# Two tiles dense, five tiles sorted by expert into 17 row blocks, the last tile dense: the expert layer of a one-layer attention and mixture-of-experts kernel

## The diff under test

Tiles 0 and 1 still meet all 8 experts (16 products, `dense_job`). For tiles 2 to 6 the kernel counts, on the chip, the place of each token in the list of each of its two experts (`choose`, `places`, `place`), and GpSimd scatters the normalised rows with indirect DMAs into a DRAM tensor `sorted_rows` with 1024 rows for each expert. A block of 128 sorted rows is loaded, transposed, split, multiplied with one expert's weights and stored back to the place that it came from (`load_block`, `turn_block`, `block_hi`, `block_lo`, `expert_block`, `halve`, `store_block`). There are 17 blocks: the first of each expert in a fixed order, then 9 whose row and expert are read from a table into registers (`table`, `value_load`). Tile 7 is multiplied with all 8 experts last, while GpSimd gathers the two result rows of each token of tiles 2 to 6 and VectorE adds them (`combine`).

The split weights of all 8 experts stay in SBUF, loaded after the buffers of the attention come free; three of them are split by GpSimd. The logits are plain float32 matmuls with 8 columns. The last output projection is first added to `yacc` by VectorE (`add_last`) and then scaled into the token rows, which replaces the scaling and the addition that ScalarE and GpSimd did. The loop of the attention stops two heads earlier, its last two heads follow outside, and each phase in the loop also writes 384 zero rows to `sorted_rows`.

```diff
...
-LAST = HEADS + 2
 FIRST = 4
+PEELED = HEADS - 2
+REGION = TOKENS
+DENSE = 2
+ENDING = TILES - 1
+SPARSE = ENDING - DENSE
+JOBS = DENSE * EXPERTS
+BLOCKS = TOP_K * SPARSE + EXPERTS - 1
+FIXED = EXPERTS
+MOVED = BLOCKS - FIXED
+TAIL = JOBS + BLOCKS
+BLANK = 3
...
+                    if g.reg is not None:
+                        row = g.times(BLANK * P, -FIRST * BLANK * P)
+                        sp.dma_start(sorted_rows[bass.ds(row, BLANK * P), :], blank).then_inc(blanked, 16)
...
+
+                j = b % 3
+                if b >= FIXED:
+                    rows[b] = sp.value_load(row_of[0:1, b - FIXED:b - FIXED + 1], min_val=0, max_val=ROWS - P)
+                    e = sp.value_load(expert_of[0:1, b - FIXED:b - FIXED + 1], min_val=0, max_val=EXPERTS - 1)
+                else:
+                    rows[b], e = WALK[b] * REGION, WALK[b]
+                if b >= 3:
+                    sp.wait_ge(bt_done, b - 2)
+                sp.dma_start(xblk[j][:, :], sorted_rows[bass.ds(rows[b], P), :]).then_inc(xblk_in[j], 16)
+                load_bias(EXPERTS + b, e)
+
+            def store_block(b):
+
+                n = JOBS + b
+                sp.wait_ge(relu_ready, n + 1)
+                sp.dma_start(sorted_rows[bass.ds(rows[b], P), :], y[n % 4]).then_inc(y_sent[n % 4], 16)
+
+            for i in range(1, 5):
+                load_expert(i)
+            load_bias(0, WALK[0])
+            for i in range(5, EXPERTS):
+                load_expert(i)
+            for k in range(1, EXPERTS):
+                load_bias(k, WALK[k])
+            sp.wait_ge(scattered, 16 * TOP_K * SPARSE)
+            for b in range(3):
+                load_block(b)
+            for b in range(BLOCKS):
+                if b == FIXED - 3:
+                    sp.wait_ge(table_ready, 2)
+                if b + 3 < BLOCKS:
+                    load_block(b + 3)
+                elif b + 3 - BLOCKS < EXPERTS:
+                    load_bias(EXPERTS + b + 3, WALK[b + 3 - BLOCKS])
+                store_block(b)
+                if b == 3:
+                    for t in range(DENSE):
+                        sp.wait_ge(f_added, JOBS - DENSE + t + 1)
+                        sp.dma_start(out[t * P:(t + 1) * P, :], xs[:, t, :]).then_inc(out_sent, 16)
+            for i in range(3, EXPERTS):
+                load_bias(EXPERTS + BLOCKS + i, WALK[i])
+            for t in range(DENSE, ENDING):
+                sp.wait_ge(combined, 2 * (t - DENSE) + 2)
                 sp.dma_start(out[t * P:(t + 1) * P, :], xs[:, t, :]).then_inc(out_sent, 16)
+            sp.wait_ge(tail_added, EXPERTS)
+            sp.dma_start(out[ENDING * P:TOKENS, :], xs[:, ENDING, :]).then_inc(out_sent, 16)
             sp.wait_ge(out_sent, 16 * TILES)
 
 
@@ -282,6 +407,9 @@
                                     base=0, pattern=[[-1, P]], channel_multiplier=1).then_inc(ident_made, 1)
             nc.gpsimd.memset(ones[:, :], 1.0).then_inc(zeroed, 1)
             nc.gpsimd.memset(sqacc[:, :], 0.0).then_inc(zeroed, 1)
+            pool.wait_ge(zeroed, 1)
+            nc.gpsimd.affine_select(out=before_me[:, :], in_=ones[:, :], compare_op=ALU.is_gt, fill=0.0,
+                                    base=0, pattern=[[1, P]], channel_multiplier=-1).then_inc(consts_made, 1)
             for c in range(HC):
                 pool.wait_ge(w_hi[0], c + 1)
                 nc.gpsimd.tensor_tensor(wl[0][:, c, :], raw[0][:, c, :], wh[0][:, c, :].bitcast(F32),
@@ -320,27 +448,61 @@
             with loop(mybir.EngineType.Pool) as r:
...
+                need(pool, f_added, n - DENSE + 1)
+                nc.gpsimd.tensor_tensor(xs[:, t, :], xs[:, t, :], y[n % 4], ALU.add).then_inc(f_added, 1)
+
+            def scatter(m):
+
+                pool.wait_ge(idx_ready, m)
+                for t in range(m * G2, min((m + 1) * G2, ENDING)):
+                    for k in range(TOP_K):
+                        nc.gpsimd.indirect_dma_start(
+                            sorted_rows[:, :], bass.IndirectOffsetOnAxis(ap=idx[:, t, k:k + 1], axis=0),
+                            yacc[:, t, :], None).then_inc(scattered, 16)
+
+            expert_lo(2)
+            add_expert(0)
+            add_expert(1)
+            expert_lo(4)
+            add_expert(2)
+            add_expert(3)
+            pool.wait_ge(blanked, 16 * (PEELED - FIRST))
+            scatter(1)
+            add_expert(4)
+            add_expert(5)
+            expert_lo(6)
+            add_expert(6)
+            add_expert(7)
+            scatter(2)
+            for n in range(8, 11):
+                add_expert(n)
+            scatter(3)
+            for n in range(11, JOBS):
+                add_expert(n)
+
+            for j in range(4):
+                pool.wait_ge(y_sent[j], 16 * len([b for b in range(BLOCKS) if (JOBS + b) % 4 == j]))
+            for t in range(DENSE, ENDING):
+                if TOP_K * (t - DENSE) >= len(landed):
+                    pool.wait_ge(combined, TOP_K * (t - DENSE - len(landed) // TOP_K + 1))
+                for k in range(TOP_K):
+                    nc.gpsimd.indirect_dma_start(landed[(TOP_K * (t - DENSE) + k) % len(landed)], None, sorted_rows[:, :],
+                                                 bass.IndirectOffsetOnAxis(ap=idx[:, t, k:k + 1], axis=0),
+                                                 ).then_inc(gathered[t], 16)
...
+            def halve(b):
+
+                n = JOBS + b
+                act.wait_ge(z_ready, n + 1)
+                if b < 4:
+                    act.wait_ge(f_added, n - 3)
+                else:
+                    act.wait_ge(y_sent[n % 4], 16 * (b // 4))
+                nc.scalar.activation(y[n % 4], z[n % 2][:, :], ACT.Relu, scale=1.0 / TOP_K).then_inc(relu_ready, 1)
...
+            def add_last(t):
+
+                dve.wait_ge(y_done, TILES * (HEADS // 2 - 1) + t + 1)
+                nc.vector.tensor_tensor(yacc[:, t, :], yacc[:, t, :], ps_out[t % 4][:, :], ALU.add).then_inc(y_added, 1)
+
+            def x2(t):
+
+                dve.wait_ge(y_added, TILES * (HEADS // 2 - 1) + t + 1)
+                link(nc.vector.scalar_tensor_tensor(xs[:, t, :], yacc[:, t, :], rs[:, t:t + 1], xs[:, t, :],
+                                                    ALU.mult, ALU.add))
+
...
+            def block_lo(b):
+
+                dve.wait_ge(bh_ready, DENSE + b + 1)
+                nc.vector.tensor_tensor(bl[2 + b % 2][:, :, :], ps_o[b % 2][:, :].rearrange("p (c i) -> p c i", i=P),
+                                        bh[2 + b % 2][:, :, :].bitcast(F32), ALU.subtract).then_inc(bl_ready, 1)
...
+            split_expert(1)
+            add_last(0)
+            add_last(1)
...
+            link(nc.vector.tensor_scalar(rs[:, :], rs[:, :], 0.5, None, ALU.mult))
+            moments(0)
+            add_last(2)
+            normalised(0)
+            for t in range(3, 6):
+                add_last(t)
+            for t in range(DENSE):
+                tile_lo(t)
+            moments(1)
             choose(0)
-            for t in range(2, 5):
-                add_bias(0, t)
-                w_lo_expert(1, t - 2)
+            normalised(1)
+            add_bias(0)
+            add_bias(1)
+            add_last(6)
+            add_last(7)
+            split_expert(3)
+            add_bias(2)
+            add_bias(3)
+            moments(2)
             choose(1)
-            w_lo_expert(1, HC - 1)
-            for t in range(5, TILES):
-                add_bias(0, t)
-
-
-            for e in range(1, EXPERTS):
-                for t in range(TILES):
-                    if t % 2 == 1 and e + 1 < EXPERTS:
-                        w_lo_expert(e + 1, t // 2)
-                    add_bias(e, t)
+            normalised(2)
+            place(1)
+            for n in range(4, 8):
+                add_bias(n)
+            moments(3)
+            choose(2)
+            normalised(3)
+            place(2)
+            split_expert(5)
+            for n in range(8, 11):
+                add_bias(n)
+            choose(3)
+            add_bias(11)
+            place(3)
+            split_expert(7)
+            add_bias(12)
+            add_bias(13)
+            table()
+            block_lo(0)
+            add_bias(14)
+            block_lo(1)
...
+            def combine(t):
+
+                dve.wait_ge(gathered[t], 16 * TOP_K)
+                for k in range(TOP_K):
+                    nc.vector.tensor_tensor(xs[:, t, :], xs[:, t, :], landed[(TOP_K * (t - DENSE) + k) % len(landed)],
+                                            ALU.add).then_inc(combined, 1)
+                    if k + 1 < TOP_K:
+                        dve.wait_ge(combined, 2 * (t - DENSE) + k + 1)
+
+            for i in range(EXPERTS):
+                add_bias(TAIL + i)
+                if i >= 1:
+                    add_tail(i - 1)
+                if i >= 3:
+                    combine(DENSE + i - 3)
+            add_tail(EXPERTS - 1)
 
...
+            def places(m):
+
```

(332 more changed lines are left out.)

405 lines of the change are left out of this document (232 added, 173 removed).

## What the kernel has to compute

```python
x = x + attention(layernorm(x))          # 32 heads of 128, decay per head, gate, output projection
h = layernorm(x)
logits = h @ W_gate + b_gate             # [1024, 8]
_, top_idx = top_k(logits, 2)
y_all = relu(einsum('sd,edh->seh', h, W_e) + b_e)     # 8 experts of 512 x 512
x = x + take_along_axis(y_all, top_idx).mean(over the two)
```

## Where the time went without the edit

| | before |
|---|---|
| time, median of 3 runs | 1378.31 us (1376.97 to 1378.35) |
| the profiled execution's span | 1375.4 us |
| TensorE busy | 1340.6 us (97%) |
| VectorE busy | 521.5 us (38%) |
| ScalarE busy | 479.9 us (35%) |
| GpSimd busy | 293.2 us (21%) |
| DMA | 63.11 MB, mean 46 GB/s |
| chain that ended last | TensorE 82%, issue 8%, GpSimd 7%, VectorE 1% |

### One profiled run, no edit

The page is one execution under the profiler, slowest core; times in us unless marked ns, Lnnn a source line. Parts: engine busy times, 40 slices in busy tenths (PEclk is TensorE's granted clock), DMA queues, the critical chain, the costliest instruction groups (busy, mean ns, idle before and its releaser), DMA issues.

```text
span 1375.4 us, 21522 instructions
## 1 busy us (share of the span) xinstructions
PE 1340.6 (97%) x7664; PEld 1161.8 (84%) x7664; DVE 521.5 (38%) x1078; ACT 479.9 (35%) x972; POOL 293.2 (21%) x218
## 2 busy tenths in 40 slices
PE   5999999999999999999999999999999997899998
PEld 4898888888888888888889898989898986678886
DVE  6233333333333333434343424243433336743332
ACT  3333333333333333333333333323333334433332
POOL 3111111111111111111111111111111113344444
PEclk9999999999999999999999999999999999999999
DMA  4111111111111111110101111111111112012111
GB/s 185 39 43 43 43 42 42 42 42 42 42 42 42 42 42 42 41 34 26 35 33 42 42 42 42 42 42 42 42 42 42 42 42 85 0 39 77 40 45 62
DMA packets 16988, 63.11 MB, mean 46 GB/s; under 512 B 1728, under 2 KB 5824, under 8 KB 12608
## 3 DMA queue, kind: packets, MB, share of 16 engines
q1 hardware_dynamic: 16960, 62.74, 13.0%
HBM read 60.64 MB, written 2.10 MB: 46 GB/s over the span
## 4 chain that ended last, share of the span: by engine, by line
PE 82%; issue 8%; POOL 7%; DVE 1%; ACT 0%; DMA 0%; POOLq 0%; SPq 0%; ACTq 0%; DVEq 0%
PE ps_proj L738 13%; PE ps_proj L740 13%; PE ps_proj L739 13%; PE ps_vo L738 9%; PE ps_vo L739 9%; PE ps_vo L740 9%; POOL xs L343 6%; PE ps_o L816 4%; PE ps_s L768 4%; PE ps_o L821 4%; PE ps_kv L811 3%; PE ps_t L766 2%; POOL xs L334 1%; POOL yacc L331 1%; DMA xs<-x 0%
## 5 line engine op out<-in xcount | busy, mean ns | idle before, releaser
L738 PE MATMUL ps_proj<-xl,wh 128*128 128x512 f32 x768 | 324.5, 423 | 1.9 <-DVE xl L558 1.9
L740 PE MATMUL ps_proj<-xh,wl 128*128 128x512 f32 x768 | 302.4, 394 | 0.0
L739 PE MATMUL ps_proj<-xh,wh 128*128 128x512 f32 x768 | 300.1, 391 | 0.0
L389 ACT ACTIVATE kn<-ps_t,cst 128x128 f32<-128x128 f32 x252 | 92.8, 368 | 516.8 <-PE ps_t L766 516.7
L601 DVE TENSOR_TENSOR pm<-ps_s,cst 128x128 f32<-128x128 f32 x252 | 73.4, 291 | 374.3 <-PE ps_s L768 374.3
L298 POOL TENSOR_TENSOR sqacc<-sqacc,sq 128x512 f32<-128x512 f32 x64 | 82.7, 1293 | 537.0 <-ACT sq L373 537.0
L310 POOL TENSOR_TENSOR qdT<-qT,cst 128x512 f32<-128x512 f32 x64 | 97.5, 1524 | 404.1 <-ACT qT L421 216.9
L738 PE MATMUL ps_vo<-wl,xh 128*128 128x256 f32 (+1 forms) x576 | 181.0, 314 | 2.5 <-DVE wl L563 2.5
L740 PEld LDWEIGHTS ps_proj<-xh,wl 128*128 128x128 f32 x768 | 144.5, 188 | 34.2
L740 PE MATMUL ps_vo<-wh,xl 128*128 128x256 f32 (+1 forms) x576 | 171.2, 297 | 0.0
L739 PE MATMUL ps_vo<-wh,xh 128*128 128x256 f32 (+1 forms) x576 | 170.7, 296 | 0.0
(11 more groups left out here) (120 smaller groups left out, 2045.0 us busy)
## 6 DMA issues: line engine op xcount, KB each, us to landing
raw<-weights SPq DMA_DIRECT2D x34, 1280.0 KB, 5.8
raw<-experts SPq DMA_DIRECT2D x7, 1024.0 KB, 6.7
cst<-head_consts SPq DMA_DIRECT2D x32, 129.5 KB, 2.1
xs<-x SPq DMA_DIRECT2D x8, 256.0 KB, 5.6
v<-b_exp SPq DMA_DIRECT2D x8, 256.0 KB, 3.5
out<-xs SPq DMA_DIRECT2D x8, 256.0 KB, 2.0
qT<-w_gate SPq DMA_DIRECT2D x1, 256.0 KB
tri_sb<-tri SPq DMA_DIRECT2D x1, 32.0 KB
```

The lines of the kernel that those rows point to most:

```text
L389: nc.scalar.activation(kn[:, :], pst[:, 0:HD], ACT.Copy, scale=cst[prev][:, KD:KD + 1]).then_inc(kn_ready, 1)
L738: nc.tensor.matmul(ps, stat[0], mov[1], start=first, stop=False)
L739: nc.tensor.matmul(ps, stat[0], mov[0], start=False, stop=False)
L740: return nc.tensor.matmul(ps, stat[1], mov[0], start=False, stop=last)
```

## A guess before measuring

TensorE was taken to bound the expert stage. Its gain of 52 us, plus 8 for an earlier start, less 14 (dense stage) and 8 (block stage), gave 38 us gained: 1340 us, between 1322 and 1361 us.

## On the chip

Change in run time: -1.7%.

| | before | after |
|---|---|---|
| time, median of 4 runs | 1378.15 us (1376.97 to 1378.35) | 1355.01 us (1353.71 to 1355.34) |
| the profiled execution's span | 1375.4 us | 1353.2 us |

The ratio is 0.9833, with a 95% interval of 0.9819 to 0.9847: faster by 23.1 us or 1.7%. The forecast was 1340 us, 38 us faster; the time lies inside the range given, and the gain is three fifths of the one forecast.

The account below looks back on a forecast made before the run.

Parts of the forecast that it names:

- transposes: Block stage: 18 more sets of four transposes come back on TensorE, 0.66 us each or a little less, 10 us.
- The products are what the stage is made of: Expert stage: TensorE runs products 2.72 us apart without idle time; leaving 41 of 64 takes 62.6 us off.
- An earlier start: Change-over to the experts: ScalarE and GpSimd lose work, so the first product should start some 8 us sooner.
- The dense stage: 16 dense products share their time with VectorE work estimated at 62 us; that and gaps around the scatter cost 14 us.
- The small matmuls: Expert stage: 24 full-width logit matmuls go, about 5 us; small logit and place matmuls come back, estimated 5 us.
- The clock: Where TensorE idles, the clock falls to 0.84; this was taken to lie within the other charges.
- The block stage: 17 blocks wait for loads issued after earlier stores, plus register loads; charged 0.5 us each, 8 us.
- The gathers hide under the last eight products: Tile 7's stage: gathering the result rows should fit under the last eight products, 22 us.
- The attention stays as it is: Attention loop: no change in time, because the zero rows use idle queues.
- The way to be slower: Block gaps keep TensorE at the lower clock: 5.1 us a product, 98 us more, about 1438 us; slower given 0.05.

## Looking back

### Why the gain came, and why it was smaller than forecast

The main cause of the faster kernel is the work left out: 41 instead of 64 products of a tile with an expert, each 2.72 us of TensorE from its start to the start of the next, and TensorE bounds that stage (it was busy 186.7 of 191.0 us there before). That is 62.6 us. The main cause of the gain being 23.1 us and not 62.6 is that TensorE now stands or does other things for much longer: between the first and the last product it spent 60.6 us on anything but products (172.1 less 41 x 2.72), against 17.2 us before (191.3 less 64 x 2.72), 43.4 us more. About half of this, 21.1 us, came in the stage of the 16 dense products (38.3 less 17.2), and 22.2 us in the stage of the 17 blocks. Together with a first product 5.4 us earlier (1173.06 instead of 1178.41 us) and an end 2.3 us longer, that makes up the whole difference of the spans: 62.6 - 43.4 + 5.4 - 2.3 = 22.3, measured 22.2 us. This is an account of two traces; no kernel with a part of the change was run, so its terms are not shown one by one by experiment.

The 43.4 us by kind, in us. The time of a matmul is taken from its start to the start of the next one, with idle time apart; "slower products" is what the products took beyond 2.72 us each.

| | before | after | more | forecast |
|---|---|---|---|---|
| TensorE idle | 4.3 | 25.2 | 20.9 | 22 for both: 14 in the dense stage, 8 in the block stage |
| slower products | 4.6 | 12.4 | 7.8 | (in the 22) |
| logits, place matmuls | 6.5 | 10.3 | 3.8 | 0: 5 less and 5 more |
| transposes | 1.8 | 12.7 | 10.9 | 10 |

**The products are what the stage is made of: held.** In the last stage eight products took 21.9 us, the forecast pace to the tenth.

**An earlier start, 8 us forecast because ScalarE and GpSimd lose work before the experts: missed in size, 2.9 us.** The first product came 5.4 us earlier, but 2.4 us of that were there already when the last output projection began (its first matmul and the first product, before and after):

```profile
1152.53 0.50 PE L738 MATMUL ps_vo<-wl,gh 128*128 128x512 f32 x1
1178.41 0.64 PE L738 MATMUL ps_vo<-wl,xh 128*128 128x512 f32 x1
...
1150.08 0.48 PE L1094 MATMUL ps_vo<-wl,gh 128*128 128x512 f32 x1
1173.06 0.39 PE L1094 MATMUL ps_vo<-el,bh 128*128 128x512 f32 x1
```

The way between the two took 23.0 instead of 25.9 us. ScalarE and GpSimd did lose the scaling and adding of `yacc`. But GpSimd now splits expert 2 from 1157.94 us on, for 4.98 us, and in just that time three tiny operations of VectorE's chain for the scale of the rows took 1.2 us each instead of 0.17 us, and an addition behind them 1.70 instead of 0.75 us: 4.1 us on the path to the first normalised tile. TensorE's longest wait, 6.7 us, was ended by an output addition that stands behind this chain in VectorE's list. The Trainium skill, page "SBUF — State Buffer", section "SBUF: two separate sides", says that VectorE and GpSimd share one pair of ports, which an instruction of either holds to its end while the other waits, and that of VectorE's instructions this concerns those in a two-port mode and, beside a GpSimd instruction that reads SBUF, those with two inputs in SBUF. The trace agrees for the operations here: each of the three tiny ones ended 0.02 to 0.03 us after one of GpSimd's operations of 1.3 us, and one with an operand in PSUM stayed at 0.16 us. That it was the splits and not something else at that time is not shown by an experiment.

**The dense stage, charged with 14 us of waits and gaps for what VectorE has to do there: held in size.** From the first product to the first block, 81.8 us passed for 43.5 us of products. Of the other 38.3 us, 16.3 us are waits that the profile names: 4.3 and 2.1 us for the counts of the sort, 3.3 us for split weights, 2.2 us for an output addition, 0.9 us for a normalised tile, and 3.5 us until the scattered rows were written and the first block loaded. Another 6.8 us are slower products. That is 23.1 us, where the kernel before had 8.9 us in its whole expert stage: 14.2 us more. The mechanism was also the one forecast, as VectorE ends most of the waits (11.9 of 16.3 us), though not by the sum of its work: it was busy 56.7 of 81.8 us, near the 62 us estimated, and yet not full. It works one list in order, waits itself for ScalarE and for TensorE, and hands the waits on. At 1192.8 us it had waited 5.6 us for a relu; ScalarE had this relu behind two copies, for which it waited 6.0 us itself for TensorE's transposes, and behind a weight split of 2.2 us. In the sort's group at 1197 us VectorE's work took 3.8 us longer beside GpSimd's splits and additions, and a 4.3 us wait of TensorE ended right behind it.

**The small matmuls, 5 us forecast to come and 5 us to go: a miss of 3.8 us.** The logits in plain float32 took 6.8 us (four times 1.7 us) and the matmuls that count places 3.5 us, partly at the lower clock: 10.3 us, where 5 us were forecast for both. The logits in three parts, with the turning of their result, had taken 6.5 us before, forecast at 5 us.

**The clock was named but not charged by itself: a real cost.** In three of the 10 us slices of the dense stage and the lead-over the mean granted clock (third number from the end) was 0.76, 0.66 and 0.66, each after TensorE had stood idle: from the level of 2.4 GHz to that of 1.2 GHz for a while, at which matmuls of 512 columns take 0.63 instead of 0.39 us.

```profile
1160.00:1170.00 10.00, 3.35 (x10) 2.32 (x9) 9.34 (x19) 1.72 (x3) 2.92 (x3) 0.76 0.00 0
1200.00:1210.00 10.00, 6.34 (x24) 5.67 (x25) 6.20 (x20) 5.33 (x10) 4.63 (x4) 0.66 0.10 33
1220.00:1230.00 10.00, 6.86 (x26) 5.28 (x27) 6.68 (x19) 7.98 (x14) 6.27 (x5) 0.66 0.08 26
```

Four products fell in such stretches, three in the dense and one in the block stage. From the first start to the last end they took 4.1, 4.9, 4.6 and 4.6 us, where a product after no idle time took 2.9 us (1173.06 to 1175.94): 6.6 us of the 12.4 us of slower products. The dense stage as a whole was at 0.90.

**The block stage, charged with 8 us for loads that come late and register reads: too low, 14.4 us.** 17 blocks took 68.4 us, 4.02 us each, so 22.2 us beyond the products. 7.7 us are transposes, 16 of the 18 sets for which 10 us were forecast. The other 14.4 us are waits and slower products. The waits by themselves were near the charge: 5.9 us for loaded rows and 2.7 us that the profile calls issue and that appear only in blocks whose expert is read from a register (0.98 us at 1287.61, 1.1 us at 1309.83), with 0.3 us of gaps too short to be listed. What the charge had no room for are 5.5 us of slower products, 1.7 us of them in the one at the lower clock and the rest 0.1 to 0.3 us in each of the others: behind transposes or a wait a product took 2.84 to 3.0 us, and none of them 2.72. SyncE's queue shows why the loads are late: the store of one block goes out and the next load right behind it, in the same list, and the load lands when TensorE already stands (columns: start, duration, queue, line, operation; then the queue's longest waits, and TensorE's wait).

```profile
1261.00 0.35 SPq L368 DMA_DIRECT2D sorted_rows<-sq  x1
1261.39 0.43 SPq L361 DMA_DIRECT2D xblk<-sorted_rows  x1
...
1272.44 0.34 SPq L368 DMA_DIRECT2D sorted_rows<-y  x1
1272.83 0.94 SPq L391 DMA_DIRECT2D out<-xs  x2
1273.81 0.66 SPq L361 DMA_DIRECT2D xblk<-sorted_rows  x1
1275.66 0.34 SPq L347 DMA_DIRECT2D spare_bias<-b_exp  x1
1276.33 0.34 SPq L368 DMA_DIRECT2D sorted_rows<-sq  x1
1278.28 0.35 SPq L361 DMA_DIRECT2D xblk<-sorted_rows  x1
```

```profile
SPq L347 <- DVE gt L978: 34.5, 16, 8.0
```

```profile
1277.89 0.66 PE L1319 MATMUL ps_o<-ident,xblk 128*128 128x128 f32 x4 [1.45 <-DMA xblk<-sorted_rows]
```

The longest of these waits, 1.45 us, follows the load that had the two stores of finished output tiles ahead of it. Two more things stand in this list. Ahead of each store is the load of a later bias (`L347`), which waits until VectorE has used up the bias in its buffer: of the queue's waits in this stage 34.5 us end with that, and 2.6 us with a relu that a store needs. And where a block's row and expert are read into registers, the load goes out 1.95 to 2.45 us after the store ahead of it (1276.33 to 1278.28 us), in the blocks before 0.38 or 0.39 us (1261.00 to 1261.39 us); four of the seven waits for rows, 3.0 of 5.9 us, fall on such blocks. Whether another queue for the stores or the biases would take the waits away, or the DMA would be late all the same, is open.

**The gathers hide under the last eight products: nearly, but the end grew.** TensorE ran through them without a wait, but the end grew from 5.7 to 8.0 us, as VectorE came late with the sums. It had waited 0.8 and 1.5 us for gathered rows and was without a pause from then on, so that it began its last bias addition 2.2 us after TensorE's last product had ended (1345.18 us). Behind that its list had the last two additions for tile 6 ahead of its last sum for tile 7:

```profile
1343.56 0.69 DVE L1076 TENSOR_TENSOR xs<-xs,yacc 128x512 f32<-128x512 f32 x1 [1.52 <-DMA xblk<-sorted_rows,idx]
...
1347.42 0.68 DVE L978 TENSOR_TENSOR gt<-ps_vo,yacc 128x512 f32<-128x512 f32 x1
1348.02 0.68 DVE L1069 TENSOR_TENSOR xs<-xs,y 128x512 f32<-128x512 f32 x1
1348.62 1.41 DVE L1076 TENSOR_TENSOR xs<-xs,yacc 128x512 f32<-128x512 f32 x2
1349.95 0.68 DVE L1069 TENSOR_TENSOR xs<-xs,sq 128x512 f32<-128x512 f32 x1
```

**The attention stays as it is: it did not get slower.** It ended at 1150.3 us after 1152.5 us before, so the zero rows written in its loop (768 KB a phase) cost nothing that shows. Why it ended 2.2 us earlier is not shown. Most of it built up little by little in the loop, and it is little more than the spread of 1.4 to 1.6 us between runs of one kernel. It was no part of the forecast, and without it the gain would have been nearer 21 us, by an estimate (23.1 less 2.2).

**The way to be slower, TensorE at the lower clock through every block: did not happen.** The mean granted clock over the block stage was 0.98; idle stretches of up to 1.5 us between blocks left it there, while one product, behind waits of 0.89 and 0.98 us with the transposes between them, took 4.6 us (1287.61 to 1292.21).

So the forecast went the right way by the right mechanism, and the missing 15 us are sizes. Of the time that is no product, about 49 us were forecast between the first and the last product (17.2 - 5 + 5 + 10 + 14 + 8) and 60.6 us came: 6.4 us of the excess in the block stage's charge, 3.8 us in the small matmuls, 0.9 us in the transposes and 0.2 us in the dense stage's charge. 2.6 us lack at the start, where a miss of 5.1 us was in part made good by the attention's earlier end, which is luck, and 2.3 us at the end.

### What to carry to other kernels

When work is taken from the bounding engine, ask what fills its stage now: here 62.6 us of products went, and 43.4 us came back. Half of it came in a stage in which the engine's jobs are few and everything that prepares the saving (statistics, counting, splitting, scattering) has to be done beside them, the other half in blocks that each bring their own transposes, loads and register reads. Read another engine's list in its order, not by its sum: VectorE was busy 69% of the dense stage and still ended most of the waits. Charge what stop and go does to the work itself, too: here the products left took 7.8 us more beyond their best pace than the 64 before. And before work is moved to an engine that seems free, look in the trace at what its neighbour's operations last while it runs.

### What the traces showed of the hardware that was not expected

Seven tiny VectorE operations on tiles in SBUF took 1.19 to 1.27 us instead of 0.17 or 0.29 us while GpSimd ran additions or subtractions of 128 x 512; they ended with GpSimd's operation, whatever their own work. One of 1 x 64 elements took 3.12 us at 1244.76 us, and one of 128 x 1 took 1.45 us at 1239.32 us; the second made the row numbers for which the last scatter waited. An addition of rows of 0.75 us took 3.38 us at 1211.95 us, beside scatter issues and two additions of GpSimd (2.54 us). Issuing one indirect DMA of 128 rows kept GpSimd 0.94 to 1.48 us, with 0.30 us between two. Reading a row and an expert number into registers put 1.6 to 2.1 us more between two DMA issues of SyncE's queue (1.95 to 2.45 us instead of 0.39 us).
